# Two batches of 32 tiles instead of three of 16, 24 and 24 for the routed experts of the last stage

**Trace summary.** The page is one execution under the profiler, slowest core; times in us unless marked ns, Lnnn a source line. Parts: engine busy times, 40 slices in busy tenths (PEclk is TensorE's granted clock), DMA queues, the critical chain, the costliest instruction groups (busy, mean ns, idle before and its releaser), DMA issues. The chain is left out here.

```text
span 4503.0 us, 49851 instructions
## 1 busy us (share of the span) xinstructions
PE 3013.8 (67%) x13632; PEld 2228.9 (49%) x13632; DVE 2681.1 (60%) x6396; ACT 1283.7 (29%) x2712; POOL 1498.0 (33%) x1457
## 2 busy tenths in 40 slices
PE   3578877767667286005777787510798889889892
PEld 1344444434344143004566665410687788778782
DVE  6988888888887945724333333227777534576412
ACT  1132333333233032002222222100233354544441
POOL 0010010001000053253344456731031174766676
PEclk8777877787777587555555556555798899989896
DMA  1000000000000331030000111101233276756783
GB/s 77 1 20 10 12 18 10 10 10 10 10 10 0 49 28 16 13 97 17 22 22 23 23 29 25 20 5 47 83 112 109 69 201 173 187 155 177 188 220 104
DMA packets 323335, 271.90 MB, mean 60 GB/s; under 512 B 119716, under 2 KB 248791, under 8 KB 322616
## 3 DMA queue, kind: packets, MB, share of 16 engines
q1 hardware_dynamic: 282936, 221.23, 17.8%
q0 software_dynamic: 40192, 48.19, 5.7%
HBM read 205.95 MB, written 65.05 MB: 60 GB/s over the span
## 5 line engine op out<-in xcount | busy, mean ns | idle before, releaser
L745 POOL TENSOR_TENSOR a_rstd<-a_var,minus_half 128x4 f32<-128x4 f32 x64 | 116.4, 1818 | 1455.3 <-DVE a_var L1198 1455.1
L1313 DVE TENSOR_TENSOR room<-room 128x1024 f32<-128x1024 f32 (+1 forms) x612 | 571.7, 981 | 27.7 <-ACT room L1083 18.9
L202 PE MATMUL bank<-weights_f,expert_hidden 128*128 128x128 f32 x1024 | 312.8, 461 | 311.0 <-ACT expert_hidden L219 311.0
L104 POOL DMA_INDIRECT gathered<-table_dram,idx_now x434 | 437.6, 1008 | 174.6 <-issue 115.8
L1822 POOL DMA_INDIRECT c_slots<-sent,c_tokens_of_slots x340 | 350.6, 1031 | 276.7 <-PE bank L1975 188.0
L202 PEld LDWEIGHTS bank<-weights_f,expert_hidden 128*128 128x128 f32 x1024 | 237.4, 322 | 374.1 <-ACT expert_hidden L219 323.9
L1858 PE MATMUL bank<-c_expert_w,weights_f 128*128 128x128 f32 x2720 | 353.7, 287 | 17.6 <-DVE c_made L2220 16.5
L1858 PEld LDWEIGHTS bank<-c_expert_w,weights_f 128*128 128x128 f32 x2720 | 348.3, 204 | 27.0 <-issue 16.2
L1309 DVE TENSOR_TENSOR room<-room 128x2048 f32<-128x2048 f32 (+1 forms) x200 | 335.7, 1713 | 26.7 <-ACT room L1081 19.2
L1858 PE MATMUL bank<-c_slots_t,c_expert_w 128*128 128x256 f32 x1360 | 345.4, 400 | 4.2 <-ACT weights_f L2040 4.0
L2040 ACT ACTIVATE weights_f<-bank,c_expert_b 128x256 f32<-128x256 f32 x680 | 279.0, 472 | 203.8 <-PE bank L1858 203.4
(11 more groups left out here) (451 smaller groups left out, 5693.8 us busy)
## 6 DMA issues: line engine op xcount, KB each, us to landing
c_expert_w<-in_weights_c SPq DMA_DIRECT2D x340, 256.0 KB
made<-c_made SPq DMA_DIRECT2D x170, 128.0 KB
results_dram<-expert_results SPq DMA_DIRECT2D x32, 512.0 KB
room<-results_dram SPq DMA_DIRECT2D x16, 1024.0 KB, 7.5
c_expert_b<-in_f_b SPq DMA_DIRECT2D x170, 64.0 KB
room<-in_adj SPq DMA_DIRECT2D x32, 256.0 KB, 5.4
sent<-c_rows_to_send SPq DMA_DIRECT2D x32, 256.0 KB, 2.4
gathered<-table_dram,idx_now POOLq DMA_INDIRECT x434, 2.4
```

Of the source, the lines that this page charges most:

```text
L104: pool.indirect_dma_start(out=dst, out_offset=None, in_=env.table_dram, in_offset=bass.IndirectOffsetOnAxis(ap=index, axis=0), bounds_chec ...
L202: ins = nc.tensor.matmul(to, lhsT=hidden[:, k, j * P:(j + 1) * P], rhs=env.w("f1_w2", k), start=e % 2 == 0 and part == 0 and j == 0, stop= ...
L745: rstd.did(g_.tensor_tensor(st.rstd[:, :], st.var[:, :], env.minus_half[:, 0:GT], ALU.pow), what, k)
L1313: ins = v.tensor_tensor(dv(side, up), sv(0, up), sv(1, up), ALU.min if side != up else ALU.max)
```

**Timings so far.**

- time, median of 3: 4503.74 us
- profiled execution, its own time: 4504.8 us
- its span: 4503.0 us
- PE busy: 3013.8 us (67%)
- DVE busy: 2681.1 us (60%)
- POOL busy: 1498.0 us (33%)
- ACT busy: 1283.7 us (29%)
- mean granted TensorE clock: 0.734

**Reference program.**

```python
def _L2_ffn_ref(x, Wr, W1s, b1s, W2s, b2s, W1p, b1p, W2p, b2p):
    B, S, D, F, E, K = (8, 1024, 128, 512, 8, 2)
    shared = gelu(x @ W1s + b1s) @ W2s + b2s
    rw = jax.nn.softmax(x @ Wr, axis=-1)
    topw, topi = jax.lax.top_k(rw, K)
    topw = topw / jnp.sum(topw, axis=-1, keepdims=True)
    mask = jnp.sum(jax.nn.one_hot(topi, E, dtype=topw.dtype) * topw[..., None], axis=-2)
    h = gelu(jnp.einsum('bsd,edf->bsef', x, W1p) + b1p)
    priv = jnp.einsum('bsef,efd->bsed', h, W2p) + b2p
    return shared + jnp.einsum('bsed,bse->bsd', priv, mask)
...
x = x + _L2_gnn_ref(_layernorm(x, axis=-1), adj, ...)
x = x + _L2_ffn_ref(_layernorm(x, axis=-1), ...)
x = x + _L3_gnn_ref(_layernorm(x, axis=-1), nodemask, adj, L3_gnn_W)
x = x + _L3_ffn_ref(_layernorm(x, axis=-1), ...)   # 8 experts, top 2, relu, hidden width 512
```

**Patch.** The last stage's 8 turns form two batches of 4 turns instead of three of 2, 3 and 3. A batch has 32 tiles, and by the same formula 39 passes, so 78 in each layer. A batch has 78 rows of 128 places, more than the 64 numbers of `tile_id`, so two comparisons read `lane_id`, which counts to 128.

```diff
-BATCH_TURNS = (2, 3, 3)
+BATCH_TURNS = (4, 4)
 MARKED = 4
 BATCHES = len(BATCH_TURNS)
 BATCH_AT = [sum(BATCH_TURNS[:b]) for b in range(BATCHES)]
...
-                link(v.tensor_tensor(CMP[:, 0:n, :], bcast(ENDS[:, :], [P, n, EXPERTS2], 1), bcast(env.tile_id[:, 0:n], [P, n, EXPERTS2], 2), ALU.is_le))
+                link(v.tensor_tensor(CMP[:, 0:n, :], bcast(ENDS[:, :], [P, n, EXPERTS2], 1), bcast(env.lane_id[:, 0:n], [P, n, EXPERTS2], 2), ALU.is_le))
...
-                link(v.tensor_tensor(hot, TILE[:, :, now].unsqueeze(3).to_broadcast(tiles), env.tile_id[:, 0:h].unsqueeze(1).unsqueeze(1).to_broadcast(tiles), ALU.is_equal))
+                link(v.tensor_tensor(hot, TILE[:, :, now].unsqueeze(3).to_broadcast(tiles), env.lane_id[:, 0:h].unsqueeze(1).unsqueeze(1).to_broadcast(tiles), ALU.is_equal))
```

**Outcome.** Run time stayed within half a per cent, up by 0.45%.

The kernel with two batches takes 4520.08 us (median of 9 runs, 4514.94 to 4530.24); the kernel before took 4500.98 us (median of 10 runs). The ratio is 1.0045, with a 95% interval of 1.0035 to 1.0055: 19 us slower. The forecast was 4479 us, on the other side.

A forecast was written before the change was run, and what follows sets the result against it. The prediction took the last stage to be bound mostly by TensorE, and at its end by GpSimd's indirect DMAs. Its terms, -58 - 7 + 20 + 10 + 10 = -25 us, gave about 4479 us, range 4440 to 4530.

The forecast's parts named there:

- The passes: Last stage: 14 of 170 passes go, at 3.7 to 4.5 us of TensorE each, saving 52 to 63 us.
- The late opening: First layer: passes open after turn 4 instead of 2, TensorE lacks filler in two turns; costs 10 us, a guess.
- The last gathers: Tail: 16 more gathers follow the last store, costing 20 us; the last layer's first 64 gathers add nothing.
- The wide matrices: List making: one-hot matrices grow from 62 and 46 to 78 columns; TensorE waits an estimated 10 us more.
- The routes: Last stage: two of six routes go, each with about 3.7 us of TensorE waiting, saving 7 us.
- The other side: TensorE starves in first layer's turns 3 and 4 and around last route, 30 us each: 4525 us; slower by over 0.2%: 0.26.

**Why the prediction was wrong.**

**The cause.** Larger batches made the kernel 19 us slower because they hold work back: passes may start later, and the last gathers must wait for more of them. Alone the one costs 35.1 us and the other 32.4 us, and with 15.9 us for wider matrices that is more than the 62.8 us which 14 fewer passes save. The parts, each measured by a kernel of its own ("old batches" are those of 2, 3 and 3 turns):

| part | us |
|---|---|
| 14 passes fewer, old batches | -62.8 |
| passes open after turns 4 and 8, first layer's gathers wait for 39 and 78 passes | +35.1 |
| last layer's gathers wait for 39 and 78 passes, 64 instead of 48 behind the last store | +32.4 |
| one-hot matrices of 78 columns instead of 46 and 62 | +15.9 |
| sum | +20.6 |
| the change itself | +19.1 |

The two kernels that delay work were compared with the one of 156 passes through the kernel before, so each of these two terms is known to about 10 us, and by the intervals of the four ratios the sum to about 13 us. It needs no other cause, but would hide one of that size. Two fewer routes, the longer list of each larger batch, and what the parts do to each other were not tested by themselves.

**The passes: right.** 52 to 63 us were forecast for 14 passes of 3.7 to 4.5 us. With 21, 28 and 29 passes in the old batches the kernel took 4436.15 us instead of 4498.97, so 62.8 us. An estimated 4 us of that come from that kernel's narrower one-hot matrices. The average over the stage was the right price, not the price at full clock.

**The late opening: the step that failed.** The prediction took 10 us, "the likeliest, an estimate without a row", since turns without passes between them would run faster. With 156 passes in the old batches, once as they are and once with only the times of opening of the change, the second kernel was 35.1 us slower. Up to the last store its trace has 19.8 us more in which PE is idle and 13.1 us more in which it is busy on the same passes, at a lower granted clock (0.70 instead of 0.87 from 3910 to 4010 us). The idle time is nearly all in waits for the turns' own steps, 27.0 us after 9.1, which passes had filled.

The trace after the change has the same, and longer lists on top. From 3160 us to the last store PE was idle for 1259.2 - 1062.5 = 196.7 us, against 1267.7 - 1106.3 = 161.4 us before, 35 us more; 18.4 us of these are waits for marks and routes (105.5 after 87.1 us). The turns without passes before 3310 us were not where it starved (136.0 us busy of 150, against 123.7). It starved where a list was made and no passes were left: from 3910 to 4010 us PE was busy for 52.6 us instead of 91.6, at a mean granted clock of 0.57 instead of 0.91, near the lower of its two levels. All passes of the first layer were done, and the second layer's first route had moved from 3765.6 to 3933.3 us, since it comes after turn 4 and not after turn 2. That route and list took 51.8 us, with PE idle for 31.0 of them; the one of 16 tiles before took 25.4 us, with 9.1 idle. The prediction had no term for this place. How much the longer lists cost by themselves is open.

**The last gathers: the size was wrong.** The 16 more behind the last store were forecast at 20 us and came to 22.4 us (97.7 us from the last store to the end, 75.3 before). The step that failed is the sentence that the last layer's other 64 gathers cost nothing, because GpSimd's 206 indirect DMAs in the tail, 264 us, are "no more than the tail from the last route to the end now lasts". It counted GpSimd's time as if the order were free, and only GpSimd's. With 156 passes in the old batches and only the last layer's gathers made to wait as in the change, the kernel was 32.4 us slower: in its trace 21.1 us behind the last store, and 7.5 us ahead of it. There GpSimd was at its most 50 us earlier, and VectorE, which waited 10.35 us for gathered rows and then added them up, was late with the bias of a pass, for which PE waited 6.0 us; for pulls PE waited 0.9 us in these 50 us. After the change GpSimd was busy for 31.7 us from 4110 to 4210 us instead of 62.7, and the gathers started at 4246.9 instead of 4140.8 us; from the last route to the end passed 384.8 instead of 333.3 us. The Trainium skill ("DMA: Bandwidth & Descriptors", the section SWDGE vs HWDGE vs iDMA) says that GpSimd builds in software the descriptors of the DMAs that it issues. The traces agree in so far as each indirect DMA keeps GpSimd busy for 1.00 us with 0.30 us between two, and a plain one takes SyncE's queue 0.36 to 0.43 us.

**The wide matrices: too small.** 10 us were forecast from PE's waits; with 78 columns alone the kernel was 15.9 us slower, 10 to 22 us by the interval, so 10 us is not ruled out. Left out were VectorE's whole time on the three operations, 63.7 us after 51.7, and TensorE's own matmuls that make the lists, 36.6 us after 28.5; its waits for the marks grew by 4.4 us. The two TENSOR_TENSOR operations cost (800 - 669) / 128 = 1.02 and (809 - 676) / 128 = 1.04 ns for each element more per partition, the TENSOR_SCALAR (382 - 349) / 128 = 0.26 ns. The Trainium skill ("VectorE: DVE Perf Modes", The perf-mode tier table) gives `tensor_scalar` on bf16 a rate four times the plain one and `tensor_tensor` at most twice, if all its tensors are 16-bit. The trace agrees with a ratio of four, 1.04 to 0.26 ns, if these TENSOR_TENSOR go at the plain rate; each has an fp32 operand.

**The routes: not seen.** 7 us were to be saved by two routes fewer. PE waited 29.0 us for four, after 22.1 us for six; one of the four kept it waiting for 14.3 us, where no passes were left. No kernel was made for this term alone.

**The other side.** The strongest way to a slower kernel was put as TensorE starving twice, for about 30 us each, and 4525 us; 4520 came. That the number is so near is in part luck. It named the first layer's turns 3 and 4, where PE had more to do than before, and the time around the last route (77.2 us busy from 4110 to 4210 us, 80.5 before); the largest gap was at the second layer's first route. The kind of cause, no backlog of passes at a route, was right, and should have been weighed above the guess of 10 us.

**By layer.** With two batches only in the first layer the kernel was 5.9 us faster, with two only in the second 20.8 us slower. Seven passes fewer should give about 31 us in either layer, at 4.5 us each; so the first layer's late opening and wider matrices took back about 25 us. Only the second layer has the last gathers (97.9 us behind the last store), and with it alone changed the passes of the first layer also ran out as the second routed its first batch (65.4 us of PE from 3910 to 4010 us, 91.6 before).

**What to carry to other kernels.**

Fewer, larger batches save the rounding of each, but a batch is also the unit in which work opens and in which results are released. Before taking the saving, write down for each list-making step which other work the busiest engine has left at that moment, for the last batch how many operations of the slowest queue must follow its last result, and which engine, working in a fixed order, will wait for those operations with other work behind it. If only one stage lacks those costs, change it alone.

**What the runs showed that was not expected.**

A pass was worth 4.5 us of time with the old batches (62.8 us for 14), as much as its mean busy time on PE, although PE was busy for only 1106 of 1268 us from 3160 us to the last store. (That kernel's matrices were a little narrower too.) And making the same 32 marks wider cost 15.9 us (10 to 22), though PE's waits for them grew by only 4.4 us: the waits leave out the 8.1 us that TensorE's own matmuls took longer, and whatever VectorE's 12.0 us more put off behind them, which was not measured.
